# A scan's products ahead of its sums: the order of two steps on TensorE in a state-space and expert kernel

## The chip, the cores and the metric

The kernel runs on one core of a Trainium2 chip. The metric is the device time of one execution in microseconds. Three runs of the kernel before took 602.01, 602.26 and 604.2 us; their median is 602.26 us.

## The reference

A layer of two parts works on x of 8 batches, 512 positions and 128 features, in float32. Cut to what matters here:

```python
# part 1: selective scan (256 inner channels, 16 states, convolution of 4 taps)
x_in, z = split(x @ W_in.T)
x_conv  = silu(depthwise_conv(x_in, conv_w) + conv_b)
dt, B, C = split(x_conv @ W_xproj.T)              # 1 + 16 + 16 columns
delta   = softplus(dt @ W_dt.T + b_dt)
deltaA  = exp(delta[..., None] * -exp(A_log))     # per channel and state
deltaB_u = delta[..., None] * B[:, :, None, :] * x_conv[..., None]
h_t = deltaA_t * h_{t-1} + deltaB_u_t             # the scan over 512 positions
y_t = sum over the 16 states of h_t * C_t
y   = (y + x_conv * D) * silu(z)
x   = layernorm(x + y @ W_out.T)
# part 2: each token goes to the best of 8 experts (128 -> 512 -> 128, gelu)
x   = layernorm(x + weight_of_best * expert_best(x))
```

## The kernel before

**Units.** The scan of one batch is cut into `NU` = 16 units. A unit is one half (128) of the inner channels and two of the 16 states, over all 512 positions. Five engines handle each unit in turn:

- ScalarE makes the decay `da` (`decay`, line 952).
- PE makes the products delta*B*u with small matmuls of `uT` against diagonals of B, into one of two banks `UB` (`make_ub`, line 624): 8 in the code, 16 in the trace, where a float32 matmul shows as two instructions. I call them ub(i).
- DVE runs the scan over `da` and `UB` into `hs` (`scan`, line 1183, two instructions). I call it scan(i).
- POOL multiplies by C: `hc` = `hs` * `csb` (`times_c`, line 1482). I call it hc(i).
- PE sums the 16 states of y in the bank `Y`, by transposing `hc` into it with accumulation (`y_sum`, line 642, 8 instructions). I call it Y(i). The first two of a batch, Y(0) and Y(1), are preceded by four transposes of the skip term x_conv * D (line 637).

**Buffers and waits.** `da`, `hs` and `hc` have `NB4` = 4 buffers. ub(i) waits until scan(i-2) has ended (semaphore `s_h`), since it overwrites its bank. scan(i) waits for ub(i), for the decay, and for hc(i-4). hc(i) waits for scan(i), for its C rows and for Y(i-4). Y(i) waits for hc(i). Y(0) and Y(1) also wait until ScalarE has copied the finished y of the batch before out of the bank (`copy_y`, line 935).

**The order on PE** is written out by hand. `slot(b, i, more)` is called 16 times for each batch. It does Y(i-4) (`YLAG` = 4; in slots 0 to 3 the last four of the batch before) and ub(i+1) (in slot 15 ub(0) of the next batch). Slot 8 (`GATE_AT`) first turns the finished y of the batch before (`turn_y`, line 652) and then does Y(4) and ub(9). ub(10) also waits for the gating of that y on DVE, since the turned y lies in its bank. The first batch has no sums in slots 0 to 3.

Behind each slot `body` puts a piece of work for the next batches: the dt projection behind slot 0 (line 563), B and C behind slot 1 (line 571), z behind 3 and 5 (line 587), B's turn behind 4 (line 581), the convolution of the batch after next behind 6, 7, 9 and 10 (line 554), the output projection behind 11 and 12 (line 602), and the turns of u behind 12 and 14 (line 594). Batches 6 and 7 have no convolution. Batch 7, the last, has none of these but the output projection of batch 6; instead it turns finished tokens (line 781) and computes their router logits (line 788), and DVE picks the experts behind the gate of its slot 8. A transposed block of tokens is copied by ScalarE (line 1049) before its logits can be computed. ScalarE's own order in batch 7 is: decay(6), the copy of y's first half, decay(7), the copy of the second.

**The other engines.** DVE does four steps of the softplus's logarithm for the next batch behind scans 4 to 7 (line 1166), gate (line 1190) and delta (line 1172) behind scan 8, the residual behind 13 and the layernorm's statistics behind 14. POOL makes u behind unit 8 and does the norm behind unit 15. Part 2, the 39 tiles of sorted tokens, follows the last batch.

Of the kernel before, what the change touches and what calls it, by code (L numbers as in the profile page):

```python
# [24 lines left out]
NU = NS  # L25
# [108 lines left out]
def wait(eng, sem, value):  # L134

    if isinstance(value, int) and value <= 0:
        return
    eng.wait_ge(sem, value)


def build(nc, x, xT, winN, winxT, winzT, conv_w, conv_b, wxT, w_dt, b_dt, a_log, d_skip, woutT, wr, w1, w2, out):
    ctx = ExitStack()
    with ctx:
# [245 lines left out]
        def loads(n, g):  # L389

            return n if g else n - 1
# [144 lines left out]
        def _(pe):  # L536
# [70 lines left out]
            def make_ub(b, i):  # L607

                p, h = divmod(i, 2)
                g, at = divmod(2 * p, SG)  # L610
                n = b.unit(i)
                if i == GATE_AT + 2:
                    wait(pe, s_yg, b.n)
                if i < NH:
                    pe.wait_ge(s_utc, NH * b.n + h + 1)
                if b.first and i in (0, SG // 2):
                    pe.wait_ge(s_dgm[i // (SG // 2)], TT)
                elif i % (NU // NGR) == 0:
                    pe.wait_ge(s_dg[g], 16 * loads(b.n + 1, g))
                wait(pe, s_h, 2 * (n if i == GATE_AT + 1 else n - 1))  # L620
                for j in range(TT):
                    for r in range(RT):
                        rows = slice(r * KR, (r + 1) * KR)
                        last = nc.tensor.matmul(token_rows(b.buffer(i), r, j), uT[rows, b.par, j, h, :],  # L624
                                                diagb[rows, g, j, :, at:at + 2], start=True, stop=True)
                last.then_inc(s_ub, 1)

            def y_sum(b, i):
                h = i % 2
                if i < NH:  # L630
                    if b.first:
                        pe.wait_ge(s_zr, 2)
                    else:
                        wait(pe, s_yc, NH * (b.n - 1) + h + 1)
                    pe.wait_ge(s_xd, NH * b.n + h + 1)
                    for j in range(TT):
                        nc.tensor.matmul(Y[:, h, j * P:(j + 1) * P], skip_of(b)[:, h, j * P:(j + 1) * P],  # L637
                                         ident[:, :], is_transpose=True, start=(j == 0), stop=False)
                pe.wait_ge(s_hc, b.unit(i) + 1)
                for a in range(2):  # L640
                    for j in range(TT):
                        last = nc.tensor.matmul(Y[:, h, j * P:(j + 1) * P], hc[:, i % NB4, a, j * P:(j + 1) * P],  # L642
                                                ident[:, :], is_transpose=True, start=False,
                                                stop=(i >= NU - NH and a == 1 and j == TT - 1))
                last.then_inc(s_y, 1)

            def turn_y(b, buf):

                pe.wait_ge(s_yc, NH * (b.n + 1))
                for h in range(NH):  # L650
                    for j in range(TT):
                        last = nc.tensor.transpose(turned_y(buf)[:, h, j * P:(j + 1) * P],
                                                   yg[:, h, j * P:(j + 1) * P], ident[:, :])
                last.then_inc(s_ty, 1)
# [36 lines left out]
            def slot(b, i, more):  # L691

                if i == GATE_AT:
                    if not b.first:
                        pe.wait_ge(s_h, 2 * b.unit(GATE_AT))
                        turn_y(b.step(-1), 1 - b.buffer(GATE_AT))
                    y_sum(b, i - YLAG)
                if i >= YLAG:
                    if i != GATE_AT:
                        y_sum(b, i - YLAG)  # L700
                elif not b.first:
                    y_sum(b.step(-1), i - YLAG + NU)
                if i + 1 < NU:
                    make_ub(b, i + 1)
                elif more:
                    make_ub(b.step(1), 0)

            def body(b):
                nb, n2 = b.step(1), b.step(2)
                for i in range(NU):  # L710
                    slot(b, i, True)
                    if i == PE_DT:
                        dt(nb)
# [42 lines left out]
            def last_body(b):  # L756
                for i in range(NU):
                    slot(b, i, False)
                    if i in (LAST_OUT, LAST_OUT + 1):
                        if i == LAST_OUT:  # L760
                            pe.wait_ge(s_lgt, 1)
                        out_proj(b.step(-1), CB, [2 * (i - LAST_OUT), 2 * (i - LAST_OUT) + 1])
                    for h in range(2):
                        early_routing(2 * (NU + i) + h - TURN)
                    if i == LAST_RANK:
                        ranks(0, PJ)
                for i in range(NU - YLAG, NU):
                    y_sum(b, i)
                pe.wait_ge(s_h, 2 * B * NU)
                turn_y(b, 1)  # L770
                pe.wait_ge(s_oa, B - 1)
                turn_tokens(EG, ub_bank(0, 0))
                pe.wait_ge(s_slot, 1)
                out_proj(b, PJ)
                logits(EG)
# [828 lines left out]
```

## Time and profile before

| | |
|---|---|
| runs | 602.01, 602.26, 604.2 us; median 602.26 |
| profiled execution | 604.94 us, its span 603.1 us |
| busy: PE, DVE, ACT, POOL | 519.0, 452.4, 391.3, 457.3 us |
| the chain that ended last, by engine | PE 50%, ACT 14%, DVE 12%, POOL 11%, waiting for nothing shown 10% |
| products on PE (line 624) | 155.7 us in 2048 matmul instructions |
| sums on PE (line 642) | 138.0 us in 1024 |
| scans on DVE (line 1183) | 293.4 us in 256 |
| C products on POOL (line 1482) | 322.3 us in 128 |
| granted PE clock, mean | 0.931 |

Times in the trace are microseconds from the span's start. In a timeline a row is a run of like instructions: its start, its length, the engine, the line, the tiles written and read, the shapes, how many instructions, and in brackets how long the engine had stood idle before and what ended that. Matmuls overlap, so a row's length is a little more than the distance to the next row's start; distances between starts are what PE spends. PE's granted clock is 1.00 at 2.4 GHz and 0.50 at 1.2 GHz.

### The profile page before, as it was taken

The page shows a single profiled execution, that of the slowest core. Times are in us where ns is not written, and L with a number is a line of the kernel's source. Part 1 is how long each engine was busy: PE and PEld are TensorE (multiplying, and loading weights), DVE is VectorE, ACT ScalarE, POOL GpSimd, SP SyncE. Part 2 cuts the span into 40 slices and gives each one's busy share as a digit, 9 for nine tenths or more (in the row PEclk, how much of TensorE's full clock was granted, in tenths as well). Part 3 has the DMA queues.
Part 4 walks back from the last instruction along what each step waited for, and adds up shares of the span by engine and source line. Part 5 has one row for each costly group of instructions (what it writes and reads, how often), then busy time and mean ns, then how long its engine had stood idle before and what let it go on. Part 6 is the DMA issues. An engine that isn't in the chain of part 4 may idle for free.

```text
span 603.1 us, 12223 instructions
## 1 busy us (share of the span) xinstructions
PE 519.0 (86%) x4511; PEld 418.6 (69%) x4511; DVE 452.4 (75%) x712; ACT 391.3 (65%) x624; POOL 457.3 (76%) x312
## 2 busy tenths in 40 slices
PE   6868999999999999999999998998986501999990
PEld 3446777786777778677777867787875400999990
DVE  4778788988988898898889889993888150366661
ACT  4899598489768858976885897772422110777750
POOL 5167997888887859988798889984566775388884
PEclk9999999999999999999999999996988655899996
DMA  6622452435444964434424333441213112122210
GB/s 213 212 90 76 140 182 82 145 123 218 156 151 134 212 138 169 168 93 152 136 100 142 123 140 89 165 154 71 72 70 145 44 53 64 41 72 72 70 40 4
DMA packets 38203, 71.17 MB, mean 118 GB/s; under 512 B 13422, under 2 KB 24050, under 8 KB 35968
## 3 DMA queue, kind: packets, MB, share of 16 engines
q1 hardware_dynamic: 35872, 66.15, 34.2%
q0 software_dynamic: 2272, 4.24, 2.2%
q8 instruction: 37, 0.61, 0.4%
q14 instruction: 22, 0.18, 0.1%
HBM read 60.85 MB, written 9.97 MB: 117 GB/s over the span
## 4 chain that ended last, share of the span: by engine, by line
PE 50%; ACT 14%; DVE 12%; POOL 11%; issue 10%; DMA 1%; POOLq 0%; SPq 0%; DVEq 0%; ACTq 0%
PE UB L624 16%; PE Y L642 12%; DVE hs L1183 6%; POOL out_dram L1554 6%; ACT da L952 5%; POOL sorted_tokens L1543 4%; PE CB L554 4%; PE PJ L554 4%; PE CB L602 3%; PE PJ L563 2%; ACT ex L904 2%; ACT relu L906 2%; PE Y L637 1%; PE CB L788 1%; ACT ex L911 1%
## 5 line engine op out<-in xcount | busy, mean ns | idle before, releaser
L1482 POOL TENSOR_TENSOR hc<-hs,csb 128x1024 f32<-128x1024 f32 x128 | 322.3, 2532 | 83.5 <-DVE hs L1183 49.0
L1183 DVE TENSOR_TENSOR_SCAN hs<-da,UB 128x512 f32<-128x512 f32 x256 | 293.4, 1200 | 53.4 <-PE UB L624 53.4
L952 ACT ACTIVATE da<-delta,A 128x512 f32<-128x512 f32 x256 | 171.9, 717 | 47.8 <-DVE hs L1183 47.7
L624 PE MATMUL UB<-diagb,uT 64*128 64x128 f32 x2048 | 155.7, 291 | 7.7 <-DVE hs L1183 7.7
L624 PEld LDWEIGHTS UB<-diagb,uT 64*128 64x128 f32 x2048 | 130.4, 189 | 30.9 <-issue 19.6
L642 PE MATMUL Y<-ident,hc 128*128 128x128 f32 x1024 | 138.0, 279 | 4.3 <-POOL hc L1482 4.3
L642 PEld LDWEIGHTS Y<-ident,hc 128*128 128x128 f32 x1024 | 118.7, 144 | 29.6 <-issue 17.6
L1408 DVE SCALAR_TENSOR_TENSOR hs<-Y,hs 128x128 f32<-128x128 f32 x39 | 13.7, 351 | 48.0 <-PE Y L833 41.8
L1554 POOL DMA_INDIRECT out_dram<-hs,num x39 | 40.4, 1036 | 11.1 <-issue 9.5
L917 ACT ACTIVATE sq<-ex,logp 128x1024 f32<-128x1024 f32 x32 | 36.5, 1147 | 12.5 <-DVE sq L1166 12.3
L824 PE MATMUL UB<-hs,da 128*128 128x128 f32 x312 | 43.2, 284 | 0.0
L1543 POOL DMA_INDIRECT sorted_tokens<-x,slot x32 | 31.2, 974 | 13.1 <-issue 13.1
L833 PE MATMUL Y<-w_sb,da 128*128 x312 | 40.9, 275 | 0.0
L824 PEld LDWEIGHTS UB<-hs,da 128*128 128x128 f32 x312 | 39.8, 200 | 0.2 <-issue 0.2
L833 PEld LDWEIGHTS Y<-w_sb,da 128*128 128x128 f32 x312 | 37.8, 192 | 0.0
L1106 ACT ACTIVATE da<-UB 128x512 f32<-128x512 f32 x39 | 23.3, 597 | 17.6 <-PE UB L824 17.6
L1563 POOL TENSOR_TENSOR rs<-ve,half_neg 128x1 f32<-128x1 f32 x39 | 22.3, 572 | 14.0 <-DVE ve L1421 12.8
L1096 ACT COPY da<-diagb 128x512 f32 x39 | 24.1, 619 | 11.0 <-DVE exps L1371 8.1
L1166 DVE SCALAR_TENSOR_TENSOR sq<-sq 128x1024 f32<-128x1024 f32 x24 | 28.8, 1201 | 0.3
L964 ACT ACTIVATE x<-rs,shifts,rstd 128x128 f32<-128x128 f32 x32 | 13.1, 484 | 23.7 <-POOL shifts L1503 23.7
L812 PE MATMUL CB<-ident,hs 128*128 128x128 f32 x20 | 5.8, 288 | 26.0 <-DMA hs<-sorted_tokens 26.0
L554 PE MATMUL PJ<-x,wconv 128*128 128x512 f32 x48 | 23.8, 618 | 0.0
(191 smaller groups left out, 594.3 us busy)
## 6 DMA issues: line engine op xcount, KB each, us to landing
csb<-C_rows SPq DMA_DIRECT2D x64, 512.0 KB, 3.7
diagb<-B_diagonals SPq DMA_DIRECT2D x15, 1024.0 KB, 6.5
sorted_tokens<-zero SPq DMA_DIRECT2D x1, 2600.0 KB, 18.4
hs<-sorted_tokens SPq DMA_DIRECT2D x39, 65.0 KB, 1.8
B_diagonals<-sz SPq DMA_DIRECT2D x2, 1024.0 KB, 6.1
xtok<-in_x SPq DMA_DIRECT2D x8, 256.0 KB, 3.2
w_sb<-in_w SPq DMA_DIRECT2D x1, 2048.0 KB, 9.7
diagb<-in_w SPq DMA_DIRECT2D x1, 2048.0 KB, 7.7
```

Of the source, the lines that this page charges most:

```text
L554: last = nc.tensor.matmul(bank, wconv[:, h, k, :], xflat[:, bass.ds(b.n * XS + k, L)], start=(k == 0), stop=(k == KC - 1))
L624: last = nc.tensor.matmul(token_rows(b.buffer(i), r, j), uT[rows, b.par, j, h, :], diagb[rows, g, j, :, at:at + 2], start=True, stop=True)
L642: last = nc.tensor.matmul(Y[:, h, j * P:(j + 1) * P], hc[:, i % NB4, a, j * P:(j + 1) * P], ident[:, :], is_transpose=True, start=False, s ...
L824: last = nc.tensor.matmul(hidden(j)[:, c * P:(c + 1) * P], w1_tile[:, j.s, c * P:(c + 1) * P], xsT[:, j.s, :], start=True, stop=True)
L833: last = nc.tensor.matmul(Y[:, j.k % 2, 0:DM], hidT[:, j.s, c * P:(c + 1) * P], w2_sb[:, c * DM:][:, bass.ds(e, DM)], start=(c == 0), stop ...
L917: nc.scalar.activation(sq[:, i % NSQ, :, :], ex[:, :, :], ACT.Square, bias=logp[:, i:i + 1]).then_inc(s_sq, 1)
L952: nc.scalar.activation(da[:, i % NB4, a, :], delta[:, b.par, h, :], ACT.Exp, scale=A[:, h, 2 * p + a:2 * p + a + 1]).then_inc(s_a, 1)
L1166: nc.vector.scalar_tensor_tensor(sq[:, i % NSQ, :, :], sq[:, i % NSQ, :, :], LOG_PQ[i][1], before, ALU.add, ALU.mult).then_inc(s_lg, 1)
L1183: nc.vector.tensor_tensor_scan(hs[:, i % NB4, a, :], da[:, i % NB4, a, :], UB[b.buffer(i)][:, :, :, a].rearrange("p j t -> p (j t)"), 0.0, ...
L1482: nc.gpsimd.tensor_tensor(hc[:, i % NB4, :, :], hs[:, i % NB4, :, :], csb[:, p % NCB, :, :], ALU.mult).then_inc(s_hc, 1)
L1543: nc.gpsimd.indirect_dma_start(xs_d, bass.IndirectOffsetOnAxis(ap=slot[:, t:t + 1], axis=0), x1[:, t, :], None).then_inc(s_sc, 16)
L1554: nc.gpsimd.indirect_dma_start(out, bass.IndirectOffsetOnAxis(ap=num[:, n % RING:n % RING + 1], axis=0), res[:, n % RING, :], None, bounds ...
```

## The change

In `slot` the block that makes ub(i+1) moves ahead of the block that makes Y(i-4). Slot 8 is unchanged, because its turn and its sum stand in an earlier branch. Nothing is added or removed, and every wait stays with its step.

```diff
                     y_sum(b, i - YLAG)
+                if i + 1 < NU:
+                    make_ub(b, i + 1)
+                elif more:
+                    make_ub(b.step(1), 0)
                 if i >= YLAG:
                     if i != GATE_AT:
                         y_sum(b, i - YLAG)
                 elif not b.first:
                     y_sum(b.step(-1), i - YLAG + NU)
-                if i + 1 < NU:
-                    make_ub(b, i + 1)
-                elif more:
-                    make_ub(b.step(1), 0)
```

PE in batch 5, from Y(4) of slot 8 to the convolution behind slot 10, before. `UB0` and `UB1` are the two product banks, L642 the sums, L554 convolution:

```order
L642 MATMUL Y<-ident,hc 128x128 x8
L624 MATMUL UB1<-diagb,uT 128x128 x8
L642 MATMUL Y<-ident,hc 128x128 x8
L624 MATMUL UB0<-diagb,uT 128x128 x8
L554 MATMUL PJ<-x1,wconv 128x512 x2
L642 MATMUL Y<-ident,hc 128x128 x8
L624 MATMUL UB1<-diagb,uT 128x128 x8
L554 MATMUL PJ<-x1,wconv 128x512 x2
```

The same place on PE now:

```order
L642 MATMUL Y<-ident,hc 128x128 x8
L624 MATMUL UB1<-diagb,uT 128x128 x8
L624 MATMUL UB0<-diagb,uT 128x128 x8
L642 MATMUL Y<-ident,hc 128x128 x8
L554 MATMUL PJ<-x1,wconv 128x512 x2
L624 MATMUL UB1<-diagb,uT 128x128 x8
L642 MATMUL Y<-ident,hc 128x128 x8
L554 MATMUL PJ<-x1,wconv 128x512 x2
```

ub(10) and ub(11) have each moved ahead of one group of sums, so that ub(9) and ub(10) stand side by side, and convolution stands behind sums instead of behind products.

PE in batch 7, slots 4 and 5, before. L637 are the skip transposes, L788 the logits, L781 turned tokens:

```order
L781 MATMUL PJ<-ident,x1 128x128 x4
L637 MATMUL Y<-ident,sq 128x128 x4
L642 MATMUL Y<-ident,hc 128x128 x8
L624 MATMUL UB0<-diagb,uT 128x128 x8
L788 MATMUL CB<-wr_sb,cx 128x8 x4
L637 MATMUL Y<-ident,sq 128x128 x4
L642 MATMUL Y<-ident,hc 128x128 x8
L624 MATMUL UB1<-diagb,uT 128x128 x8
```

The same place on PE now:

```order
L781 MATMUL PJ<-ident,x1 128x128 x4
L624 MATMUL UB0<-diagb,uT 128x128 x8
L637 MATMUL Y<-ident,sq 128x128 x4
L642 MATMUL Y<-ident,hc 128x128 x8
L788 MATMUL CB<-wr_sb,cx 128x8 x4
L624 MATMUL UB1<-diagb,uT 128x128 x8
L637 MATMUL Y<-ident,sq 128x128 x4
L642 MATMUL Y<-ident,hc 128x128 x8
```

ub(5) and ub(6) have moved ahead of the skip transposes, which wait for ScalarE's copies of y, and of the sums.

## Rows read from the trace of the kernel before

**Rows 1.** The page, parts 1 and 4: busy time, and the chain by engine.
```profile
PE 519.0 (86%) x4511; PEld 418.6 (69%) x4511; DVE 452.4 (75%) x712; ACT 391.3 (65%) x624; POOL 457.3 (76%) x312
...
PE 50%; ACT 14%; DVE 12%; POOL 11%; issue 10%; DMA 1%; POOLq 0%; SPq 0%; DVEq 0%; ACTq 0%
```

**Rows 2.** Three stretches: start:end length, busy by engine, granted clock, DMA share, GB/s.
```profile
210.53:263.27 52.74, 52.12 (x469) 39.82 (x469) 46.47 (x49) 40.75 (x62) 44.13 (x23) 1.00 0.51 147
371.22:386.46 15.24, 11.64 (x122) 10.07 (x121) 15.24 (x13) 8.76 (x14) 13.88 (x8) 1.00 0.43 142
411.46:423.97 12.51, 12.50 (x70) 11.39 (x71) 3.49 (x4) 1.78 (x4) 4.70 (x2) 0.50 0.12 44
```

**Rows 3.** PE's timeline, B and C projections of batch 0 and batch 4.
```profile
36.65 1.96 PE L571 MATMUL CB<-xc,wbc 128*96 128x512 f32 x4
38.54 2.13 PE L624 MATMUL UB<-diagb,uT 64*128 64x128 f32 x32
...
246.87 1.96 PE L571 MATMUL CB<-xc,wbc 128*96 128x512 f32 x4
248.66 1.04 PE L642 MATMUL Y<-ident,hc 128*128 128x128 f32 x8
```

**Rows 4.** PE's timeline, from slot 8 of batch 5 to slot 4 of batch 6.
```profile
321.66 1.03 PE L652 MATMUL UB<-ident,yg 128*128 128x128 f32 x8
...
328.60 1.03 PE L642 MATMUL Y<-ident,hc 128*128 128x128 f32 x8
329.56 1.19 PE L624 MATMUL UB<-diagb,uT 64*128 64x128 f32 x16
...
347.66 1.19 PE L624 MATMUL UB<-diagb,uT 64*128 64x128 f32 x16 [0.61 <-DVE hs L1183]
...
360.21 0.66 PE L637 MATMUL Y<-ident,cx 128*128 128x128 f32 x4 [0.35 <-ACT yg L935]
...
361.67 1.19 PE L624 MATMUL UB<-diagb,uT 64*128 64x128 f32 x16
```

**Rows 5.** A stretch in slots 10 and 11 of batch 7, columns as in rows 2.
```profile
441.04:444.45 3.41, 3.41 (x18) 3.32 (x16) 3.22 (x3) 2.24 (x4) 3.41 (x2) 0.50 0.32 118
```

**Rows 6.** Delta: its instances (ns min/median/max), then POOL and DVE in batch 5.
```profile
L1172 DVE SCALAR_TENSOR_TENSOR delta<-sq,relu x7: 1194/3226/3230, 61.8 to 376.4; 128x1024 f32<-128x1024 f32 x7
...
323.75 2.35 POOL L1482 TENSOR_TENSOR hc<-hs,csb 128x1024 f32<-128x1024 f32 x1 [1.54 <-PE Y L642]
...
323.95 3.23 DVE L1172 SCALAR_TENSOR_TENSOR delta<-sq,relu 128x1024 f32<-128x1024 f32 x1
327.10 6.76 DVE L1183 TENSOR_TENSOR_SCAN hs<-da,UB 128x512 f32<-128x512 f32 x6
```

**Rows 7.** Timelines of DVE (scans 3, 4 and 7), then of PE, batch 6.
```profile
356.70 4.55 DVE L1183 TENSOR_TENSOR_SCAN hs<-da,UB 128x512 f32<-128x512 f32 x4 [1.55 <-PE UB L624]
...
369.64 2.32 DVE L1183 TENSOR_TENSOR_SCAN hs<-da,UB 128x512 f32<-128x512 f32 x2
...
372.01 1.09 PE L652 MATMUL UB<-ident,yg 128*128 128x128 f32 x8 [0.79 <-DVE hs L1183]
...
381.14 1.20 PE L624 MATMUL UB<-diagb,uT 64*128 64x128 f32 x16 [1.41 <-DVE hs L1183]
```

**Rows 8.** PE's timeline in batch 7, and the copy of y by ScalarE.
```profile
397.31 1.19 PE L624 MATMUL UB<-diagb,uT 64*128 64x128 f32 x16
...
408.45 0.63 PE L781 MATMUL PJ<-ident,x 128*128 128x128 f32 x4
411.47 1.11 PE L637 MATMUL Y<-ident,sq 128*128 128x128 f32 x4 [2.38 <-ACT yg L935]
...
430.28 1.07 PE L652 MATMUL UB<-ident,yg 128*128 128x128 f32 x8
...
439.87 1.19 PE L624 MATMUL UB<-diagb,uT 64*128 64x128 f32 x16 [3.35 <-DVE hs L1183]
...
410.84 0.57 ACT L935 COPY yg<-Y 128x512 f32<-128x512 f32 x1
```

## The prediction, made before the result was known

> **What bounds the kernel now.** I read the page first, then the busy time by stretch, then PE's timeline, since PE leads both the busy shares (86%, against 76% of POOL and 75% of DVE) and the chain that ended last (50%) [rows 1]. The stretches say where that holds. From conv to conv of batches 3 and 4 lie 52.74 us, of which PE works 52.12: there nothing but PE's own work and its few stalls counts. In batch 6 from 371.22 to 386.46 PE works 11.64 of 15.24 us and DVE all 15.24: DVE sets the pace, since this batch has no convolution for PE. And in batch 7 from 411.46 to 423.97 PE is busy throughout at a granted clock of 0.50, the lower of its two levels, 1.2 instead of 2.4 GHz [rows 2]. So three questions: does PE's work change in batches 1 to 5, what becomes of DVE's chain in batch 6, and does the clock still fall in batch 7.
>
> I call ub(i) the products of unit i, Y(i) its sums. Today slot i is Y(i-4), ub(i+1), then a piece of other work; afterwards it is ub(i+1), Y(i-4), other work. ub(i+1) still needs the end of scan(i-1), whose bank it overwrites. It now asks for it one Y earlier, 0.97 us (328.60 to 329.56) [rows 4], and every Y comes one ub, 1.13 us, later in its slot.
>
> **PE's own work: about +0.5 us.** No instruction is added or taken away. What can change is the price of going from one kind to another. The B/C projection takes 1.89 us before the next ub can start (36.65 to 38.54, in batch 0, where there are no sums yet) and 1.79 before a Y (246.87 to 248.66) [rows 3]: entering ub from wide matmuls costs 0.10. But each slot enters ub once and leaves it once in both orders, so this should cancel, and in slot 9 two ub now stand side by side, which saves an entry. The step Y to wide matmul occurs nowhere in the trace. From the nearest rows it is between 0 and the 0.10 of the other change. Some 12 slots of each of 6 batches have it, so 0 to +7.2 us. I take it near 0, since wide matmuls to Y, the same pair the other way round, shows no extra time, and put +0.5.
>
> **Batches 1 to 5: PE some 1.7 us later in all.** Waits removed: in slot 4 the first Y of a batch waits for ScalarE's copy of the last y, 0.35 us in batch 6 (360.21), and ub(5) stands behind it [rows 4]. With ub(5) ahead, that 0.35 is covered. Wait added: slot 8 is not changed, so gate and delta of DVE come when they did. Delta starts at 323.95, 0.20 after a POOL product, and takes 3.23 us where it can take 1.19; the scan behind it, scan(9), runs from 327.10 to 329.4 [rows 6]. Today ub(11) comes at 329.56, just after it, without a stall. It would now be ready at 328.60, so PE stands 0.9 us with only sums and convolution queued behind. From there the products keep today's times, and sums and other work run 0.97 later, up to ub(1) of the next batch, which waits for scan(15) today too, 0.61 us at 347.66 [rows 4]. There one Y that used to be done ahead still has to be done. From ub(1) to the next slot 8 that is +0.97 - 0.35 = +0.6 us; with ub(11) 0.1 earlier than today, +0.53 a batch. It holds where delta takes over 3.2 us, which it does in the median of its 7 instances [rows 6]. I count four such passages, one without (-0.1), and -0.35 in batch 1, where no such stall lies ahead: +1.7 us by slot 8 of batch 6, and +1.06 at ub(1) of that batch.
>
> **Batch 6: +2.1 us, by DVE.** Scan(3) and scan(4) start with their products, 356.70 today [rows 7], +1.06 then, so scan(4) ends at 362.3 and the first log step at 363.6. Scan(5) runs to 365.9. POOL's hc(4) needs the buffer that Y(0) frees. Y(0) now follows ub(5) (about 362.0 + 1.13 + 1.36 for it and the skip transposes, 361.67 - 360.21 less 0.1 [rows 4]) and ends at 364.5, so hc(4) holds 364.6 to 367.0, a duration as of the row at 323.75 [rows 6]. The second log step wants to start at 365.9. The trace shows that such a step and a POOL product don't run together (delta 3.23 against 1.19), so it starts at 367.0. Then log 1.2, scan(6) 2.3, log 1.2, scan(7) 2.3: end at 374.0, where today it ends at 371.96 (369.64 + 2.32). Turning y waits for just this at 372.01 [rows 7]: +2.1. Today's stalls there, 0.79 and 1.41 (381.14), show that PE can't be the later one.
>
> The Trainium skill (SBUF — State Buffer, "SBUF: two separate sides") says that DVE and GpSimd share a port pair by an exclusive lock: whichever starts first has it for its whole instruction. By that rule the log steps, with two SBUF inputs, lose a turn whenever a POOL product got in just ahead. The row of delta agrees; what more it could cost here is a rival below.
>
> **The clock in batch 6: +0.85 us.** In slot 10 Y(6) used to run while PE waited for scan(9), which leaves the 1.41 us at 381.14 [rows 7]. Now ub(11) is ahead of it and PE stands about 2.5 us. The nearest rows: 1.41 us here left the clock at 1.0 [rows 2, 7]; 3.35 us in batch 7 (ahead of 439.87) and 2.38 us behind light matmuls of 8 columns (ahead of 411.47) ended at 0.5 [rows 2, 5, 8]. A fall of the length of the short ones, some 3.4 us at half speed, costs 1.7 us; a gain is excluded. I take half.
>
> **Batch 7: the wait before 411.47.** The first Y of slot 4 waits for a copy that ScalarE starts at 410.84, behind a copy of PE's turned tokens of slot 3 (408.45): 3.0 us from that row to this [rows 8]. PE stands 2.38 us of it, ub(5) is behind, the clock falls, and 12.5 us of work run at half speed, a loss of 6.2 us. With ub(5) ahead PE stands only 2.38 - 1.13 = 1.3 us, which is like the 1.41 that left the clock alone. I take it as staying at 1.0. The sum, by PE: ub(1) at 397.31 + 2.2 = 399.5 (PE's stalls in slots 8 and 10 of batch 6 tie its products to DVE, and slot 15's to those); to the turned tokens 11.14 as today + 0.97 for the extra Y = 411.6; + 3.0 = 414.6 for the first Y of slot 4. From there to slot 8 today takes 430.28 - 411.47 = 18.8; less the 6.2 of the clock and less ub(5), now ahead of it, that is 11.5. Slot 8 at 426.1 instead of 430.28 [rows 8]: -4.2 us. Scan(8), whose ub(8) is now ahead of Y(3), lets DVE's gate start 0.35 sooner. DVE then picks experts, PE stands at ub(11) for 4.1 instead of 3.35 us, and the clock falls there as today but possibly for twice as long: -1.5 (ub(12) no longer behind Y(7)) to +1.5, taken +0.5. Behind the last scan the program is the same.
>
> **Sum.** -4.2 - 0.35 + 0.5 + 0.85 + 0.5 = -2.7 us against the profiled execution's 604.94 us (span 603.1): **602.2**. (The +1.7, +1.06 and +2.1 to +2.2 are stations of one delay, already in the -4.2.) The median of the runs shown is 602.26, itself 2.7 below the profiled one; since the low spells of the clock are what could be shorter in those runs, and the -4.2 is one such spell, I do not take it off the median. Against the median the forecast is no change.
>
> **Rivals.**
> *Slower, by the step Y to wide matmul (0.12).* If each costs 0.10 us, 72 of them make 7.2 instead of 0.5: 608.9. It decides from 0.05 each on. For it: the entry into ub costs that much. Against: none from wide to Y.
> *Slower, the clock falls in batch 7 all the same (0.10).* PE still stands 1.3 us between light work. A short fall (3.4 us) gives 603.9, one as long as today's 608.4.
> *Slower, by lost turns of DVE against POOL (0.08).* My times leave the third and fourth log step of batch 6 within 0.1 us of a POOL product's end. Each lost turn is 2.35 us there: 604.6 with one, 606.9 with two. In batches 1 to 5 slack of 2.4 us between scan(7) and slot 8 covers one.
> *Faster (0.15).* The clock holds in batch 6 (-0.85), no log step waits (-1.2), and ub(12) ahead of Y(7) brings its 1.5 us (-2.0): 598.2.
> *My forecast (0.55):* 599.2 to 605.2, by the halves left open above.
>
> That the change does nothing at all is not likely, since PE's matmuls run in the written order and the two orders stall in different places.
>
> **Numbers.** A measurement of this kernel can tell about 0.5% from no change, 3 us. Faster by more than that: the fourth rival, 0.15. Slower: the first, most of the second and third, 0.25. Within: 0.60. The range 599.0 to 607.0 leaves out the far half of the first rival, the long fall, and the best of the last.
>
> **What would show it.** Right: a stall of about 0.9 us at ub(11) of batches 1, 2, 4, 5; the period of such a batch 53.3 instead of 52.7; no wait for ScalarE's copy in slot 4 of batches 1 to 6; turning y in batch 6 two us later; clock 1.0 from 410 to 430, slot 8 of batch 7 near 426.1. Wrong: a first wide matmul that starts late behind Y; a low spell around 415; log steps of 2 us and more in several batches; or slot 8 of batch 6 earlier than today.

## The result, and the profile after

The kernel with the change takes 598.32 us (median of 14 runs, 595.82 to 600.88), the kernel before, in alternation with it, 602.13 (14 runs, 600.38 to 605.42). The ratio is 0.9928, with a 95% interval of 0.9904 to 0.9952: 0.7% faster, 3.8 us. That is more than the 0.5% that a measurement can tell, where no change was forecast, and it lies 0.7 us below the low end of the range, 599.0. The forecast of 602.2 was too slow by 3.9 us. In what follows the medians are over all runs, and the ratios leave out those more than 1.5% above the fastest run of the same kernel.

The profiled execution of after takes 597.59 us, its span 595.7, against 604.94 and 603.1 before: 7.4 us between the spans, twice the difference of the medians. The kernel before has executions near 600.7, near 602.3 and near 605, and the profiled one is of the last group. Experiment 8 shows what separates the last group from the first.

The page of after, parts 1 and 4, answers to [rows 1]. PE is busy 9.9 us less with the same 4511 instructions, and its share of the chain is 36% instead of 50%. Part of the 9.9 us is work that no longer runs at the low clock:

```profile
PE 509.1 (85%) x4511; PEld 409.4 (69%) x4511; DVE 459.2 (77%) x712; ACT 390.2 (66%) x624; POOL 444.2 (75%) x312
...
PE 36%; DVE 22%; issue 14%; POOL 13%; ACT 10%; DMA 4%; SPq 0%; POOLq 0%; DVEq 0%; ACTq 0%
```

**Where the two traces part.** The start of the turn of y (line 652) in slot 8 is a mark that every batch has:

| slot 8 of batch | 1 | 2 | 3 | 4 | 5 | 6 | 7 | last product of all (ub) |
|---|---|---|---|---|---|---|---|---|
| before | 110.82 | 163.46 | 216.19 | 268.93 | 321.66 | 372.01 | 430.28 | 452.17 |
| after | 109.70 | 162.18 | 214.75 | 267.44 | 320.02 | 370.70 | 422.33 | 444.74 |
| after less before | -1.12 | -1.28 | -1.44 | -1.49 | -1.64 | -1.31 | -7.95 | -7.43 |

So nearly all comes between slot 8 of batch 6 and slot 8 of batch 7, and the batches ahead of it bring a little instead of costing something.

**Batch 7.** The stretches of after, with the columns of [rows 2]. The first is from batch 2's slot 8 to batch 3's, the second from ub(5) of batch 7 to its slot 8, the third the only stretch at a low clock between that slot and the last product:

```profile
162.18:214.75 52.57, 51.19 (x470) 39.01 (x469) 48.00 (x49) 40.53 (x61) 38.21 (x21) 1.00 0.68 162
408.29:422.33 14.04, 12.79 (x138) 11.84 (x137) 9.22 (x9) 8.58 (x15) 9.09 (x5) 1.00 0.20 78
429.97:436.80 6.83, 4.87 (x30) 4.65 (x31) 6.41 (x6) 3.99 (x6) 3.09 (x2) 0.50 0.19 74
```

PE's timeline of after in batch 7, which answers to [rows 8]:

```profile
395.90 1.19 PE L624 MATMUL UB<-diagb,uT 64*128 64x128 f32 x16
...
407.73 0.64 PE L781 MATMUL PJ<-ident,x 128*128 128x128 f32 x4
408.29 1.20 PE L624 MATMUL UB<-diagb,uT 64*128 64x128 f32 x16
410.74 0.66 PE L637 MATMUL Y<-ident,sq 128*128 128x128 f32 x4 [1.25 <-ACT yg L935]
...
422.33 1.07 PE L652 MATMUL UB<-ident,yg 128*128 128x128 f32 x8
...
431.93 2.08 PE L624 MATMUL UB<-diagb,uT 64*128 64x128 f32 x16 [4.59 <-DVE hs L1183]
```

PE works on ub(5) while ScalarE copies, stands 1.25 us where it stood 2.38, and the granted clock stays at 1.00, 2.4 GHz, over the whole second stretch. Before, it was 0.50 for 12.5 us there [rows 2]. From ub(1) to slot 8 this batch takes 422.33 - 395.90 = 26.43 us; before it was 430.28 - 397.31 = 32.97 [rows 8]. At ub(11) PE stands 4.59 instead of 3.35 us and the clock is low for 6.83 us instead of 3.41 [rows 5]. Between slot 8 and the last product 0.5 us is given back (-7.95 to -7.43). The longer spell need not come from the longer stand: experiment 3 has the old stand of 3.35 us there, and a low spell as long as after's (the stretch is shown there).

**Batches 1 to 5.** PE in batch 5, then ub(1) and slot 4 of batch 6, after; to be read against [rows 4]. The first row is ub(11), the second ub(1), the third ub(4):

```profile
327.83 1.19 PE L624 MATMUL UB<-diagb,uT 64*128 64x128 f32 x16 [1.11 <-DVE hs L1183]
...
345.80 1.19 PE L624 MATMUL UB<-diagb,uT 64*128 64x128 f32 x16 [0.62 <-DVE hs L1183]
...
355.68 1.20 PE L624 MATMUL UB<-diagb,uT 64*128 64x128 f32 x16
356.80 1.09 PE L642 MATMUL Y<-ident,hc 128*128 128x128 f32 x8
357.73 1.02 PE L587 MATMUL PJ<-x,winz 128*128 128x512 f32 x2
358.69 1.20 PE L624 MATMUL UB<-diagb,uT 64*128 64x128 f32 x16
359.81 0.66 PE L637 MATMUL Y<-ident,cx 128*128 128x128 f32 x4
```

The new stall at ub(11) is there (1.11 us), the old one at the next ub(1) is unchanged (0.62, before 0.61), and slot 4 waits for no copy any more. Yet from slot 8 to slot 8 of batches 2 and 3 PE works 51.19 of 52.57 us. Before, the same stretch read as follows:

```profile
163.46:216.19 52.73, 52.12 (x470) 39.81 (x468) 47.07 (x49) 40.75 (x61) 38.84 (x21) 1.00 0.67 165
```

The same 470 matmuls keep PE 0.93 us less busy and it stands 0.77 us more (the new stall, less the wait for the copy, about 0.35): the new order is itself cheaper for PE, by a little more than the stands have grown. Why these matmuls cost less in this order, no run shows.

**Batch 6.** DVE and POOL of after around scans 3 to 7, where [rows 7] has the same place before:

```profile
355.92 4.69 POOL L1482 TENSOR_TENSOR hc<-hs,csb 128x1024 f32<-128x1024 f32 x2 [1.37 <-PE Y L642]
361.51 2.40 POOL L1482 TENSOR_TENSOR hc<-hs,csb 128x1024 f32<-128x1024 f32 x1 [0.91 <-PE Y L642]
```

```profile
359.24 2.45 DVE L1166 SCALAR_TENSOR_TENSOR sq<-sq,ex 128x1024 f32<-128x1024 f32 x1
361.62 2.32 DVE L1183 TENSOR_TENSOR_SCAN hs<-da,UB 128x512 f32<-128x512 f32 x2
363.86 1.19 DVE L1166 SCALAR_TENSOR_TENSOR sq<-sq 128x1024 f32<-128x1024 f32 x1
```

And PE's slot 8 and ub(11) of that batch:

```profile
370.70 1.09 PE L652 MATMUL UB<-ident,yg 128*128 128x128 f32 x8 [1.04 <-DVE hs L1183]
...
379.83 1.19 PE L624 MATMUL UB<-diagb,uT 64*128 64x128 f32 x16 [2.44 <-DVE hs L1183]
```

POOL's hc waits for the sum that frees its buffer, which now stands behind a product, and the first step of the softplus's logarithm (a log step), ready at 359.24, ends only 1.1 us behind POOL's two products (355.92 + 4.69 = 360.61). It takes 2.45 us; before it took 1.39. The later step takes 1.19. In batches 1 to 5 of after the first log step takes 2.44 or 2.45 us as well, without a visible cost. The Trainium skill (SBUF — State Buffer, "SBUF: two separate sides") says that of the two engines the one that starts first keeps their shared port pair for its whole instruction; the trace agrees: 2.45 us is 1.37 us of waiting for POOL and a little over one step's 1.19, less what their modelled ends overlap.

### The profile page after: what moved, and what is told of

Its sections match the earlier page's. It is cut to its first block, busy times and chain, and to the rows that moved or that the text cites. A ratio compares the mean times of both kernels' runs of the same rounds, so it can differ in the third digit from the quotient of the medians.

```text
span 595.7 us, 12223 instructions
## 1 busy us (share of the span) xinstructions
PE 509.1 (85%) x4511; PEld 409.4 (69%) x4511; DVE 459.2 (77%) x712; ACT 390.2 (66%) x624; POOL 444.2 (75%) x312
## 4 chain that ended last, share of the span: by engine, by line
PE 36%; DVE 22%; issue 14%; POOL 13%; ACT 10%; DMA 4%; SPq 0%; POOLq 0%; DVEq 0%; ACTq 0%
DVE hs L1183 13%; PE UB L624 12%; PE Y L642 9%; POOL out_dram L1554 6%; POOL sorted_tokens L1543 4%; DVE sq L1166 4%; ACT da L952 4%; DMA csb<-C_rows 2%; PE CB L602 2%; PE PJ L563 2%; PE PJ L554 2%; POOL hc L1482 1%; ACT ex L904 1%; PE CB L554 1%; ACT relu L906 1%
## 5 line engine op out<-in xcount | busy, mean ns | idle before, releaser
L1482 POOL TENSOR_TENSOR hc<-hs,csb 128x1024 f32<-128x1024 f32 x128 | 309.1, 2429 | 89.5 <-PE Y L642 57.9
L624 PEld LDWEIGHTS UB<-diagb,uT 64*128 64x128 f32 x2048 | 128.6, 187 | 63.0 <-DVE hs L1183 39.3
L624 PE MATMUL UB<-diagb,uT 64*128 64x128 f32 x2048 | 152.4, 288 | 15.7 <-DVE hs L1183 15.7
L642 PE MATMUL Y<-ident,hc 128*128 128x128 f32 x1024 | 139.6, 280 | 3.5 <-POOL hc L1482 3.5
L642 PEld LDWEIGHTS Y<-ident,hc 128*128 128x128 f32 x1024 | 112.3, 142 | 17.5 <-POOL hc L1482 3.9
L554 PE MATMUL PJ<-x,wconv 128*128 128x512 f32 x48 | 22.6, 592 | 0.0
```

The source lines that it names most:

```text
L554: last = nc.tensor.matmul(bank, wconv[:, h, k, :], xflat[:, bass.ds(b.n * XS + k, L)], start=(k == 0), stop=(k == KC - 1))
L1482: nc.gpsimd.tensor_tensor(hc[:, i % NB4, :, :], hs[:, i % NB4, :, :], csb[:, p % NCB, :, :], ALU.mult).then_inc(s_hc, 1)
```

## Experiments

**Theory.** The gain is the exchange of two pairs in batch 7, ub(5) and ub(6) ahead of what waits for ScalarE: PE then stands half as long and the clock holds. **Rival.** The gain is spread: ub a step earlier everywhere, so that scans start sooner. A third question is why batches 1 to 5 cost nothing. The experiments stand in the order of the argument, not of their numbers.

The kernels are written with one condition, which says in which slots the product goes ahead. With `ahead = True` it is the change, with `False` the kernel before. Each diff below is against the condition shown last. Their line numbers lie a little above those of before.

**1. The new order in the last batch alone.**

```diff
+                def next_ub():
+                    if i + 1 < NU:
+                        make_ub(b, i + 1)
+                    elif more:
+                        make_ub(b.step(1), 0)
+                ahead = b.last
+                if ahead:
+                    next_ub()
                 if i >= YLAG:
                     if i != GATE_AT:
                         y_sum(b, i - YLAG)
                 elif not b.first:
                     y_sum(b.step(-1), i - YLAG + NU)
-                if i + 1 < NU:
-                    make_ub(b, i + 1)
-                elif more:
-                    make_ub(b.step(1), 0)
+                if not ahead:
+                    next_ub()
```

> The new order in batch 7 alone; batches 0 to 6 as before. Theory 1 (most of the gain is batch 7, where ub(5) no longer stands behind the wait for ScalarE's copy and the clock doesn't fall around 410 us): granted clock 1.0 up to slot 8 of batch 7, that slot some 6 us earlier than in the kernel before in the profile, 599 to 600 us in the timed runs. Rival (the gain is gathered a little in each batch, batch 7 only shows it): 602 us, as before.

Measured: 599.01 us (10 runs, 598.33 to 600.15) against 602.28 (30 runs), ratio 0.9939 [0.9915, 0.9963]. Its stretch from ub(5) to slot 8 of batch 7:

```profile
409.96:424.00 14.04, 12.79 (x138) 11.84 (x137) 9.22 (x9) 8.58 (x15) 9.22 (x5) 1.00 0.24 77
```

It is the second stretch of after, 1.67 us later, with the same 14.04 us and the clock at 1.00; slot 8 comes 6.28 us earlier than in the kernel before. Sixteen slots of 128 bring 3.3 of the change's 3.8 us.

**2. The new order in all batches but the last.**

```diff
-                ahead = b.last
+                ahead = not b.last
```

> The new order in batches 0 to 6, batch 7 as before. Theory 1: the slots save about 1.4 us by the start of batch 7 and the low spell around 410 us is there, so 600.5 to 601 us. Rival (gain gathered in each batch): 598 to 599 us.

Measured: 603.17 us (12 runs, 597.54 to 606.62), ratio 0.998 [0.9947, 1.0013]: no gain. I had expected some 1.5 us, since the batches ahead of the last come earlier, and in the profiled execution they do (ub(1) of batch 7 at 395.12, even 0.8 ahead of after's 395.90). What takes it back is seen only in the spread. Four of the twelve runs take 597.5 to 598.8 us at mean clocks of 0.933 to 0.938, the other eight 602.9 to 606.6 at 0.920 to 0.928. The profiled execution is one of the four:

```profile
409.27 0.66 PE L637 MATMUL Y<-ident,sq 128*128 128x128 f32 x4 [2.38 <-ACT yg L941]
```

```profile
409.27:422.31 13.04, 13.04 (x136) 11.85 (x137) 7.79 (x7) 6.28 (x11) 8.88 (x4) 1.00 0.22 80
```

PE stands the same 2.38 us as before [rows 8], and this time the clock doesn't fall. So the old order makes a fall possible and not certain; with the new one's stand of 1.25 us there is none in the profiled executions of after and of experiments 1, 3, 5 and 6. The gain needs the last batch. The eight longer runs have mean clocks at or below the lowest of any run of before, 0.928, so the new order in the batches ahead may bring low spells of its own, as in batch 6 of experiment 7; no trace of such a run of this experiment exists.

**3. Only two slots: 4 and 5 of the last batch.**

```diff
-                ahead = not b.last
+                ahead = b.last and i in (4, 5)
```

> The new order in slots 4 and 5 of batch 7 alone: two pairs of steps exchanged. Theory 1: about as much as the new order in all of batch 7, 599 to 600.5 us, no low spell before slot 8 of batch 7. Rival 2 (batch 7 gains by its later slots 11 to 15, where scans no longer wait for sums ahead of their products): under 1 us of gain, 601.5 us.

Measured: 599.11 us (9 runs, 597.79 to 600.25), ratio 0.993 [0.9903, 0.9956]. The stretch from ub(5) to slot 8:

```profile
410.28:424.41 14.13, 12.88 (x137) 11.92 (x137) 8.77 (x8) 8.62 (x15) 10.95 (x5) 1.00 0.27 86
432.50:439.35 6.85, 5.35 (x31) 5.13 (x32) 5.96 (x6) 4.45 (x7) 4.67 (x2) 0.50 0.19 77
```

The second line is the low spell behind the stand of 3.35 us at ub(11), in the old order. Two exchanged pairs bring 3.2 us. The rival of a spread gain is left with the remaining half microsecond, which is within the noise of these medians.

**7. The new order everywhere but in those two slots.**

```diff
-                ahead = b.last and i in (4, 5)
+                ahead = not (b.last and i in (4, 5))
```

> The changed kernel with the old order in slots 4 and 5 of batch 7 alone. Theory 1 (the gain is these two slots): it gives back nearly all of the gain of the change, 602 to 603 us, with a low spell near 410 us in most executions; the run with the old order in all of batch 7 took 603.2. Rival (other slots of batch 7): 598 to 599 us.

Measured: 602.01 us (12 runs, 597.87 to 607.0), against 600.99 (17 runs), ratio 0.999 [0.9955, 1.0025]. Taking the two pairs back takes the whole gain back. The profiled execution is the longest of them, 607.0 us. Its wait in slot 4, then three of its low spells, in batch 6 and in batch 7 ahead of and behind slot 8:

```profile
413.41 1.12 PE L637 MATMUL Y<-ident,sq 128*128 128x128 f32 x4 [2.38 <-ACT yg L941]
```

```profile
382.13:385.55 3.42, 3.42 (x26) 2.87 (x25) 3.30 (x3) 3.00 (x4) 2.53 (x2) 0.54 0.24 63
412.85:423.09 10.24, 9.68 (x54) 8.80 (x56) 2.33 (x2) 2.21 (x5) 2.35 (x1) 0.51 0.17 51
440.16:446.98 6.82, 6.67 (x44) 6.22 (x46) 4.61 (x5) 3.72 (x6) 4.70 (x2) 0.52 0.25 79
```

The first is the fall in batch 6 to which the prediction gave a half: it can happen, and didn't in the profiled execution of after. How often it does, these traces don't tell. Of the 14 runs of after five took 599.7 to 600.9 us at mean clocks of 0.927 or 0.928, where the profiled one has 0.935; none of the five has a trace.

**4. The old order, and the stand filled with useless work.** If the clock alone made the gain, then two wide matmuls, whose result nothing reads, ahead of the skip transposes of slot 4 should do nearly as well. They have to wait for the turned tokens, so part of the stand stays.

```diff
                 (kernel before, in y_sum, ahead of the skip transposes)
+                if b.last and i == 0:
+                    pe.wait_ge(s_xTc, 4)
+                    for k in range(2):
+                        nc.tensor.matmul(PJ[:, :], ident[:, :], xc[:, b.par, 0, :], start=True, stop=True)
```

> The order of before in all slots, and two more float32 matmuls of 512 columns (four instructions, some 1.7 us) into the free bank PJ, in the time in which PE waits for ScalarE's copy of y ahead of the first sum of slot 4 in batch 7; their result is never read. They start when the copy of the turned tokens is done. Theory 1, that the fall of the clock behind that wait is what costs, not the order as such: the clock stays at 1.0 up to slot 8 of batch 7 although PE has more to do, and the kernel is faster than before, 599 to 600.5 us. Rival (the order costs, since ub(5) stands behind the wait; the clock is a side show): 602 us or a little more.

Measured: 600.92 us (12 runs, 599.1 to 602.36), ratio 0.9968 [0.9945, 0.9991]; faster than before, though less than expected. PE in slot 4, and the stretch up to slot 8, which comes at 425.15:

```profile
410.34 1.98 PE L634 MATMUL PJ<-xc,ident 128*128 128x512 f32 x4 [0.68 <-ACT cx L1060]
412.16 0.60 PE L642 MATMUL Y<-ident,sq 128*128 128x128 f32 x4
```

```profile
409.00:425.15 16.15, 15.47 (x146) 13.01 (x146) 9.36 (x9) 8.62 (x15) 11.76 (x6) 1.00 0.26 85
```

Work is added and the kernel gets faster, by 1.4 us: the low clock is part of what the wait costs. The other 1.8 us, up to what experiment 3 gives, are put down to ub(5) and ub(6), which here still stand behind the wait and the filler. The profiled executions bear that out: from slot 8 of batch 6 to slot 8 of batch 7 they take 58.27 us (first trace of before), 54.04 (experiment 8), 52.56 (here) and 51.12 (experiment 3). Keeping the clock up is worth 5.7 or 1.5 us, by the length of the spell, and the exchange itself some 1.4, the filler's own delay included. The 0.3% is by itself less than a measurement of this kernel can tell from nothing; but no run here takes over 602.4 us, where 11 of the 30 runs of before take 604 or more.

**8. The kernel before, once more.** No edit. It asks whether the long low spell of the first trace is typical.

> The kernel before, once more, for a second profile. If the time of an execution of it is set by how long the low spell behind 410 us lasts, this one is at 600.2 to 602.5 us with a spell under 10 us there, or at 604 to 605.6 us with one of over 10 us. If the spell has no bearing, the two don't go together.

Measured: 600.72 us. Its wait, slot 8 and the two parts of the stretch between them:

```profile
411.85 0.66 PE L637 MATMUL Y<-ident,sq 128*128 128x128 f32 x4 [2.38 <-ACT yg L941]
...
426.44 1.07 PE L652 MATMUL UB<-ident,yg 128*128 128x128 f32 x8
```

```profile
412.58:416.00 3.42, 3.42 (x25) 2.87 (x23) 0.00 (x0) 0.92 (x2) 1.79 (x1) 0.50 0.48 153
416.00:426.44 10.44, 10.44 (x111) 9.55 (x109) 7.80 (x7) 4.62 (x8) 7.08 (x4) 1.00 0.16 53
```

The same instructions after the same stand run 3.4 us at half speed instead of 12.5 or more [rows 2]. Slot 8 comes 3.84 us earlier than in the first trace and the span is 4.2 us shorter (598.9 against 603.1). Of the 47 runs of before that stand beside these experiments 23 lie between 600.2 and 601.3, near this one, 7 between 602.1 and 602.5, and 17 between 604.0 and 605.7, near the first. The 4.2 us between the two traces of before are why the profiled executions overstate the change (7.4 against 3.8).

**5. The old order in slot 10 alone.** The stall at ub(11) is new, and slot 10 is where ub(11) stands. There the sum goes back in front:

```diff
-                ahead = not (b.last and i in (4, 5))
+                ahead = not (i == 10 and not b.first)
```

> The changed kernel with the old order in slot 10 alone (batches 1 to 7): Y(6) again ahead of ub(11), in the time in which PE now stands for scan(9). Theory: the stall of 1.2 us at ub(11) in batches 1 to 5 goes, ub(12) comes a Y earlier than in the changed kernel, and four to five batches become some 1 us shorter each, so 4 us in all: 594 to 595 us against 598.3 for the change, period of batches 2 to 5 near 51.6 us. Rival: the stall moves to ub(1) of the next batch, which waits for scan(15), and the period stays 52.6 us.

Measured: 594.5 us (6 runs, 592.4 to 596.41) against 600.99 (17 runs), ratio 0.9865 [0.9828, 0.9903]. PE around slot 10 of batch 5, and at ub(1) of batch 6:

```profile
323.80 1.04 PE L642 MATMUL Y<-ident,hc 128*128 128x128 f32 x8
325.07 1.19 PE L624 MATMUL UB<-diagb,uT 64*128 64x128 f32 x16 [0.24 <-DVE hs L1189]
...
342.20 1.19 PE L624 MATMUL UB<-diagb,uT 64*128 64x128 f32 x16 [0.60 <-DVE hs L1189]
```

And batch 4's slot 8 to batch 5's, and a low spell in batch 6:

```profile
265.51:317.27 51.76, 51.24 (x470) 39.11 (x469) 48.00 (x50) 40.66 (x61) 43.09 (x23) 1.00 0.39 129
377.69:384.52 6.83, 6.07 (x36) 5.63 (x38) 5.21 (x5) 6.38 (x8) 5.38 (x3) 0.50 0.24 77
```

The stand falls from 1.11 to 0.24 us, the period from 52.6 to 51.76 us, and PE's busy time stays at 51.24, the low value of the new order. That settles the third question: each batch holds +0.9 us of stall and -0.9 us of cheaper work. The version is 1.3% faster than before, where the change is 0.7%. In batch 6 the stand of 2.44 us doesn't go but splits, into 1.56 us ahead of ub(11) and 1.03 ahead of ub(12), and the low spell shown begins in the second of these: the old order in slot 10 doesn't always keep the clock up there.

**6. Experiment 5 in batches 1 to 6, and a filler in slot 10 of the last.** In batch 7 of after a low spell of 6.8 us goes with the stand at ub(11). Four useless wide matmuls ahead of ub(11) occupy PE meanwhile:

```diff
-                ahead = not (i == 10 and not b.first)
+                ahead = not (i == 10 and not b.first and not b.last)
+                if b.last and i == 10:
+                    pe.wait_ge(s_xTc, 6)
+                    for k in range(4):
+                        nc.tensor.matmul(PJ[:, :], ident[:, :], xc[:, b.par, 0, :], start=True, stop=True)
```

> As the run before, but batch 7 keeps the new order in slot 10 and PE does four more float32 matmuls of 512 columns (3.4 us, result never read) into the free bank PJ ahead of ub(11) there, where it otherwise stands over 4 us while DVE picks the experts. If the fall of the clock behind that stand costs what it seems to, the clock stays at 1.0 until some 450 us and this is 1 to 2 us faster than the run before, 593 us; if DVE sets the pace there whatever PE's clock is, no difference.

Measured: 592.61 us (6 runs, 590.91 to 594.96), ratio 0.9839 [0.9802, 0.9875]. PE at ub(11) of batch 7, then the stretch behind it, and a short low spell left in batch 6:

```profile
424.24 3.60 PE L707 MATMUL PJ<-xc,ident 128*128 128x512 f32 x8
428.98 1.19 PE L624 MATMUL UB<-diagb,uT 64*128 64x128 f32 x16 [1.14 <-DVE hs L1193]
```

```profile
428.98:449.25 20.27, 16.83 (x173) 15.07 (x174) 19.61 (x31) 5.82 (x11) 18.00 (x11) 1.00 0.42 156
377.57:380.98 3.41, 3.37 (x23) 3.14 (x24) 3.41 (x4) 3.34 (x4) 2.74 (x2) 0.51 0.46 150
```

PE stands 1.14 us instead of 4.59, and behind it the clock is 1.00. This is the fastest version, 8.4 us below before by the medians and some 5.4 below the change by the two ratios. That it beats experiment 5 is not certain, as their intervals overlap, and little of the difference is the filler's: of the 3.3 us between the two profiled spans (594.0 and 590.7) 2.1 lie ahead of slot 8 of batch 7, where the two kernels are the same and the low spell in batch 6 was 6.83 us in one and 3.41 in the other. Behind that slot, up to the last product, this version takes 20.13 us, experiment 5 20.87 and after 22.41.

## Why the prediction was wrong

The terms of its sum, beside what the first trace of before and the trace of after give:

| term | forecast | measured |
|---|---|---|
| slot 8 of batch 7 | -4.2 | -7.95 |
| of it, ub(1) of batch 7 | +2.2 | -1.41 |
| of it, from there to slot 8 | -6.4 | -6.54 |
| gate starts sooner | -0.35 | -0.28 for the gate, 0 for scan(9) |
| low clock behind slot 10 of batch 7 | +0.5 | +0.5 from slot 8 on |
| half a fall of the clock in batch 6 | +0.85 | 0 in this execution |
| PE's own work | +0.5 | inside the first line |
| sum | -2.7 | -7.4 |

**What failed** is the delay that the prediction carried from batch 1 to ub(1) of batch 7, its parts "Batches 1 to 5: PE some 1.7 us later in all" and "Batch 6: +2.1 us", with PE's own work on top. ub(1) of batch 7 came 1.41 us sooner instead of 2.2 us later. That is 3.6 of the 4.7 us between the sums; the rest is the +0.5 and the +0.85, which stood in lines of their own, less the gate's 0.35. That 602.2 - 3.6 comes within 0.3 us of the measured median is chance, since the sum was set against a long execution of before. In this:

- *PE's own work, "about +0.5 us".* This is the term with the wrong sign. The prediction looked for what the exchange adds (the step Y to wide matmul) and found a bound above. What it set aside without a row was a gain: "each slot enters ub once and leaves it once in both orders, so this should cancel". It did name one saved entry in slot 9, but put no number on it. Busy PE over the same 470 matmuls went from 52.12 to 51.19 us a batch, and with slot 10 put back it stayed at 51.24. By distances between starts, a slot of sum, product and convolution takes 3.87 us instead of 3.91. A sum takes 0.93 us ahead of a wide matmul, where in the old order it took 0.97 behind one and 1.02 between two products. The pair ub(9), ub(10) takes 2.05 us, where each takes 1.12 by itself. The 0.10 for entering ub, read in batch 0, is hardly there where a sum precedes: the B/C projection takes 1.81 us to the next ub in after and 1.79 to the next sum before. From ub(9) of batch 0 to slot 8 of batch 1, where no new stall lies, it is 47.43 us instead of 48.68: -1.25, where the prediction had -0.35 for batch 1.
- *The wait for ScalarE's copy, "0.35".* It was sized by PE's idle time alone. From z's matmul to what follows it in batch 1 PE spent 1.47 us before and spends 0.95 now, so 0.5 us went.
- *The stall at ub(11), "0.9".* Right in place and kind, 1.11 us in size in batch 5. It was counted for four batches; delta takes 3.23 us or more in five batches of after, batches 1 to 5.
- *Each batch "+0.53".* With these, -0.16 a batch (52.57 against 52.73). The expected period of 53.3 was never there.
- *Batch 6, "+2.1".* A log step was held by POOL's later product, as the prediction said, but the first, not the second, and it took 1.1 us more than before (2.45 against 1.39), where the wait forecast was also 1.1 (365.9 to 367.0). Against that, scan(5) no longer waits for its product, 0.36 us before. Slot 8 moved by +0.55 against ub(1) of the batch (from -1.86 to -1.31), where +1.04 was meant.

Two of the signs that the prediction named for being wrong came: log steps of 2 us and more in several batches, and slot 8 of batch 6 earlier than before (370.70 against 372.01).

**What held.** The mechanism that carries the gain: PE's stand in slot 4 of batch 7 is 1.25 us (1.3 forecast), the clock holds, and ub(1) to slot 8 is 6.54 us shorter (6.4). Experiments 1, 3 and 7 show that this place carries the change's gain, from both sides. The stand of 2.44 us in slot 10 of batch 6 (2.5) and the longer one in batch 7 (4.59, 4.1 forecast) are there. The half microsecond given back behind the latter has the forecast size by luck: the prediction tied a spell twice as long to the longer stand, and experiment 3 has that length (6.85 us) behind the old stand of 3.35 us. The earlier gate came too, by 0.28 us (431.73 to 423.50, against 7.95 for the turn), but DVE's step at line 1279 then took 1.61 us instead of 1.35, and scan(9) kept none of it.

**The rivals.** The slower ones by the step Y to wide matmul and by a fall of the clock in batch 7 did not come about. Of the third the lost turn is there, at the first log step and not at the third or fourth; where it counts, in batch 6, it is part of 0.55 us and not 2.35. The faster one gave 598.2, very near, but for other reasons: no log step was to wait (one did) and ub(12) was to bring 2 us (0.5 us was lost there instead). Its number is no merit of its reasons.

**The base.** The prediction set its sum against the profiled 604.94 and not against the median, since the spell that the change removes could be shorter in other runs. That choice held: all terms as measured give 604.94 - 7.4 = 597.5, which is the profiled execution of after and 0.8 us below its median, while off the median of the three runs of before they would give 594.9. Experiment 8 shows why: the spell costs 6.2 us in the first trace of before and 1.7 in the second (3.42 us at half speed), and most runs of before are shorter than the first trace's.

## What to carry to other kernels

Where PE stands for a copy or another engine, put work that doesn't depend on it in front of the wait, and ask of each moved step, slot by slot, whether the step that it has passed had been covering a stand there: the same exchange gains in slots 4 and 5 of the last batch and loses in slot 10, and the mixture was faster than either order throughout (experiments 5 and 6). Let the range for the price of a new order reach below zero, and read the price from PE's busy time over a whole period. Where the clock falls in a profile, look at more than one execution before the spell is put into a sum, or tied to the length of the stand ahead of it.

## What was not expected of the hardware

- **One stand, three outcomes.** After the same 2.38 us stand in slot 4 of batch 7 the granted clock was low for more than 12.5 us (first trace of before), for 3.4 us (experiment 8), and not at all (experiment 2). Between the two traces of before this makes 4.2 us. The Trainium skill (TensorE: Matmul & The Clock Gate, "What's actually happening") says of a kernel's start that the chip's watch over PE's activity runs freely, so that one kernel sees different numbers of slow matmuls from run to run; the two traces of before agree, in the middle of a kernel.
- **Useless matmuls can pay.** Two of them (1.98 us of PE) took 1.4 us off the kernel before. Four (3.60 us), with slot 10's order changed back in batches 1 to 6, are in the fastest version.
- **Order has a price of its own.** The same matmuls in another order kept PE busy for 0.93 us less in 52.7 us, apart from its stands (52.12 and 51.19 us). The cause is open.
